# One program block for three phases, layer norms in parts, and a new order inside the local layers

**Profile.** How to read it: one execution, slowest core, us unless ns; L and a number is a source line. 1 busy time by engine, 2 the same in 40 slices (tenths; PEclk the granted TensorE clock), 3 DMA queues, 4 the chain that set the end, 5 groups by cost and what they waited for, 6 DMA issues and landing times.

```text
span 290.7 us, 6834 instructions; the slowest of 8 cores (280.0 to 290.7 us)
## 1 busy us (share of the span) xinstructions
PE 256.5 (88%) x2507; PEld 170.6 (59%) x2507; DVE 203.5 (70%) x444; ACT 169.7 (58%) x451; POOL 177.9 (61%) x188
## 2 busy tenths in 40 slices
PE   5999689999999999999779789788899799888883
PEld 5678475455455555458445457665675465666772
DVE  2525967978988979337788869769567879886222
ACT  2543205765766655740364778766857958966640
POOL 8002901979999858960697868947427939874200
PEclk9999966999999999999989999999999999999999
DMA  6994000000000000000011011010101010110000
GB/s 159 234 311 181 1 0 2 1 2 3 0 2 2 0 3 3 2 2 2 0 36 36 2 37 39 6 34 2 36 2 37 1 38 2 36 43 1 2 18 19
DMA packets 4256, 9.76 MB, mean 34 GB/s; under 512 B 880, under 2 KB 1808, under 8 KB 3968
## 3 DMA queue, kind: packets, MB, share of 16 engines
q1 hardware_dynamic: 4224, 9.33, 12.1%
HBM read 6.41 MB, written 0.29 MB: 23 GB/s over the span
## 4 chain that ended last, share of the span: by engine, by line
PE 22%; DVE 14%; ACT 10%; issue 5%; ACTq 0%; DVEq 0%
PE bank_a L1182 5%; ACT local_probs L1334 4%; DVE local_rot L1401 2%; PE bank_t L1189 2%; PE bank_sc L1204 2%; PE bank_f L1263 2%; PE bank_p L121 2%; DVE local_ssq L1404 2%; PE bank_ol L1227 2%; DVE local_newton L1417 2%; DVE local_neg_max L1437 1%; PE bank_p L1213 1%; ACT L1369 1%; PE bank_f L1273 1%; PE bank_a L1236 1%
## 5 line engine op out<-in xcount | busy, mean ns | idle before, releaser
L743 ACT ACTIVATE probs<-bank_s 128x464 f32<-128x464 f32 x80 | 42.9, 556 | 17.0 <-PE bank_s L634 13.3
L776 DVE TENSOR_REDUCE max_part<-bank_m 116x1 f32<-116x512 f32 x80 | 51.1, 674 | 2.1 <-PE bank_m L605 1.8
L931 POOL TENSOR_TENSOR sums<-sums,probs 128x580 f32<-128x580 f32 x28 | 39.6, 1415 | 4.0
L1535 POOL TENSOR_TENSOR local_probs<-local_probs,local_rsum 128x512 f32<-128x512 f32 x20 | 21.2, 1061 | 26.7 <-DVE local_rsum L1442 26.6
L1334 ACT ACTIVATE local_probs<-bank_sc,local_neg_max 128x128 f32<-128x128 f32 x80 | 28.2, 371 | 15.4 <-DVE local_neg_max L1437 15.4
L1182 PE MATMUL bank_a<-ffn,rows_hT 128*128 128x512 f32 x60 | 31.3, 620 | 4.7 <-DVE local_rot L1401 3.9
L605 PE MATMUL bank_m<-k,q 128*116 128x512 f16 x80 | 32.4, 410 | 3.1 <-DVE max_part L776 3.1
L931 POOL TENSOR_TENSOR sums<-probs 128x580 f32<-128x580 f32 x16 | 22.6, 1413 | 19.5 <-ACT probs L743 18.4
L633 PE MATMUL bank_s<-q,k 128*128 128x116 f16 (+1 forms) x128 | 32.2, 293 | 0.3 <-ACT probs L743 0.3
L634 PE MATMUL bank_s<-q,k 128*128 128x116 f16 (+1 forms) x128 | 31.9, 291 | 0.0
L1520 POOL TENSOR_TENSOR local_rot_sin<-local_qk,rope_l 128x256 f32<-128x256 f32 x40 | 29.3, 758 | 3.3 <-ACT local_qk L1303 3.3
(11 more groups left out here) (209 smaller groups left out, 590.3 us busy)
## 6 DMA issues: line engine op xcount, KB each, us to landing
ffn<-in_ffn SPq DMA_DIRECT2D x2, 1668.0 KB, 16.9
v_mix<-v_now SPq DMA_DIRECT2D x20, 128.0 KB, 2.4
mla_vo<-in_mla_vo SPq DMA_DIRECT2D x1, 644.0 KB, 7.6
rope<-in_rope SPq DMA_DIRECT2D x1, 640.0 KB, 18.4
early<-in_early SPq DMA_DIRECT2D x1, 322.0 KB, 5.4
x<-in_x_own SPq DMA_DIRECT2D x1, 320.0 KB, 3.3
mla_qk<-in_mla_qk SPq DMA_DIRECT2D x1, 260.0 KB, 6.4
wmod<-in_wmod SPq DMA_DIRECT2D x1, 256.0 KB, 6.5
```

Source lines behind the costliest of these rows:

```text
L743: act.activation(out, of, ACT.Exp).then_inc(exp_done, 1)
L776: dve.tensor_reduce(max_part[0:T, u % 2, t, j:j + 1], bank_m[(u * MAXIMA + i) % NMB][0:T, :], AX.X, ALU.max, negate=True).then_inc(max_fre ...
L931: pool.tensor_tensor(sums[:, u % 2, n, :], before, probs[:, t, :], ALU.add).then_inc(sum_step, 1)
L1535: pool.tensor_tensor(probs[:, t.two, h], probs[:, t.two, h], rsum[:, t.two, h, :, None].to_broadcast([P, PAIRS, P]), ALU.mult).then_inc(p_ ...
```

**Starting point.**

| of the kernel before | |
|---|---|
| median of 3 runs | 291.99 us |
| the profiled execution's own time | 292.47 us |
| its span, slowest core (core 0) | 290.7 us |
| spans of the 8 cores | 280.0 to 290.7 us |
| TensorE matmul busy | 256.5 us, 88% of the span |
| VectorE busy | 203.5 us, 70% |
| GpSimd busy | 177.9 us, 61% |
| ScalarE busy | 169.7 us, 58% |

**Computes.**

```python
mod = (silu(c) @ wmod).reshape(B, 6, 1, -1)
sa, ca, ga, sb, cb, gb = (mod[:, n] for n in range(6))
# ga and gb keep their sign, and their size is at least 0.25
h = layernorm(x) * (1 + ca) + sa
x = x + ga * attention(h, W_DQ, b_DQ, ...)       # q, k, v from latents of 32, softmax over 1024 keys
h = layernorm(x) * (1 + cb) + sb
x = x + gb * local_layers(h, ...)

def local_layer(x):                              # two of these
    q, k, v = split(shift_token(x) @ wqkv)
    q, k = rotary(l2norm(q) * qs, l2norm(k) * ksc)
    x = x + softmax_in_windows(8 * q @ k.T) @ v @ wo
    h = layernorm(shift_token(x)) * lg + lb
    a, g = split(h @ w1 + b1)
    return x + (a * gelu(g)) @ w2 + b2
```

**Change tried.**

- All three phases are put into one program block, so nothing stops all engines between them. Each dependence across a former border gets a semaphore of its own, and the PSUM banks of the phases are allotted in a new order.
- The first layer norm is done by groups: own tiles first, then the other four. SiLU of c is computed as c / (1 + exp(-c)), with the exponential on ScalarE and the rest on VectorE, so ScalarE needs no table but the one with exponential and logarithm. The wait for early data, the turning of tiles, `repeat_weights` and the spare matmuls change places.
- The last stack is projected and added in three parts (tile 0; tiles 1 and 2; tiles 3 and 4). VectorE makes the normalised and modulated rows of a part in two fused operations per tile; before, it normalised, and GpSimd multiplied and added for all tiles but the first. The parts after the first are stages in the order of the layers.
- The shift of the feed-forward bias moves from the heads to the layers. The layer norm's gain is no longer multiplied into w1 by GpSimd, but is one more factor in the VectorE operation that makes `hn`. The rotary tables of the second layer are made later in the heads.
- 12 and 14 spare matmuls at the two former borders go away; the first phase has 23 instead of 13 ahead of the query projection.
- Nearly every number in the planned times of the layers changes, most by less than 3. The head table stays as it was, but for the output parts and the shift.

```diff
-            def deviations():
-
-                var, raw, half, prod = (newton[:, i, :] for i in range(4))
-                dve.wait_ge(stat_done, 2 * NX)
-                dve.tensor_scalar(var, mv[:, :, 1], EPS, None, ALU.add)
-                dve.wait_ge(rstd_raw, 1)
+            def deviations(k):
+
+                cols = slice(GROUPS[k].start, GROUPS[k].stop)
+                var, raw, half, prod = (newton[:, i, cols] for i in range(4))
+                dve.wait_ge(stat_done, 2 * GROUPS[k].stop)
+                dve.tensor_scalar(var, mv[:, cols, 1], EPS, None, ALU.add)
+                dve.wait_ge(rstd_raw, k + 1)
                 dve.scalar_tensor_tensor(out=half, in0=raw, scalar=-0.5, in1=raw, op0=ALU.mult, op1=ALU.mult).then_inc(rstd_step, 1)
-                dve.wait_ge(rstd_step, 1)
+                dve.wait_ge(rstd_step, 3 * k + 1)
                 dve.tensor_tensor(prod, half, var, ALU.mult).then_inc(rstd_step, 1)
-                dve.wait_ge(rstd_step, 2)
-                dve.scalar_tensor_tensor(out=rstd[:, :], in0=prod, scalar=1.5, in1=raw, op0=ALU.add, op1=ALU.mult).then_inc(rstd_step, 1)
-
-            def normalise():
-                dve.wait_ge(rstd_step, 3)
-                for i in range(NX):
+                dve.wait_ge(rstd_step, 3 * k + 2)
+                dve.scalar_tensor_tensor(out=rstd[:, cols], in0=prod, scalar=1.5, in1=raw, op0=ALU.add, op1=ALU.mult).then_inc(rstd_step, 1)
+
+            def modulation():
+
+                dve.wait_ge(exp_done, 1)
+                dve.tensor_scalar(den[:, 0:1], exp_c[:, :], 1.0, None, ALU.add).then_inc(silu_step, 1)
+                dve.wait_ge(silu_step, 1)
+                dve.reciprocal(den[:, 1:2], den[:, 0:1]).then_inc(silu_step, 1)
+                dve.wait_ge(silu_step, 2)
+                dve.tensor_tensor(g.silu_c[:, :], ec("ct"), den[:, 1:2], ALU.mult).then_inc(silu_step, 1)
+
+            def normalise(k):
+                dve.wait_ge(rstd_step, 3 * k + 3)
+                for i in GROUPS[k]:
...
             statistics(0)
+            deviations(0)
+            normalise(0)
+            modulation()
             statistics(1)
-            deviations()
-            normalise()
+            deviations(1)
+            normalise(1)
...
-            act.wait_ge(early_in, 16)
-            act.activation(g.silu_c[:, :], ec("ct"), ACT.Silu).then_inc(silu_done, 1)
             act.preload_act_table_set(EXP_LN)
 
-            def deviations():
+            def modulation():
+                act.wait_ge(early_in, 16)
+                act.activation(exp_c[:, :], ec("ct"), ACT.Exp, scale=-1.0).then_inc(exp_done, 1)
+
+            def deviations(k):
+                cols = slice(GROUPS[k].start, GROUPS[k].stop)
                 act.wait_ge(eps_set, 1)
-                act.wait_ge(stat_done, 2 * NX)
-                act.activation(lnv[:, :], mv[:, :, 1], ACT.Ln, bias=g.eps[:, 0:1]).then_inc(var_ln, 1)
-                act.wait_ge(var_ln, 1)
-                act.activation(newton[:, 1, :], lnv[:, :], ACT.Exp, scale=-0.5).then_inc(rstd_raw, 1)
+                act.wait_ge(stat_done, 2 * GROUPS[k].stop)
+                act.activation(lnv[:, cols], mv[:, cols, 1], ACT.Ln, bias=g.eps[:, 0:1]).then_inc(var_ln, 1)
+                act.wait_ge(var_ln, k + 1)
+                act.activation(newton[:, 1, cols], lnv[:, cols], ACT.Exp, scale=-0.5).then_inc(rstd_raw, 1)
...
+            deviations(0)
+            modulation()
             modulation_columns()
-            deviations()
-            repeat_weights()
+            deviations(1)
             modulate(0, slice(0, 448), bank_xt[0], 4)
             modulate(1, slice(448, OWN), bank_xt[1], LT)
             modulate(2, slice(OWN, S), bank_xt[2], NX)
+            repeat_weights()
...
-            keep_warm(pe, g, bank_k[0], 8)
+            keep_warm(pe, g, bank_k[0], 17)
+            pe.wait_ge(early_in, 16)
+            turn(0)
             modulation_columns()
-            keep_warm(pe, g, bank_k[0], 5)
-            turn(0)
+            keep_warm(pe, g, bank_k[0], 4)
             turn(1)
+            keep_warm(pe, g, bank_k[0], 2)
             down_queries()
             absorb()
             down_keys()
-            keep_warm(pe, g, bank_xt[0], 12)
...
-PARTS = (range(0, 3), range(3, LT))
+PARTS = ((range(0, 3), range(3, LT)), (range(0, 1), range(1, 3), range(3, LT)))
...
             def queries(u, j):
+                if u == 0:
+                    pe.wait_ge(g.wq_lo, 4)
                 bank_q.wait_free(pe, ("query", u, j))
                 pe.matmul(bank_q.data[:, 0:width(j)], g.wq[:, u, :], g.cq[:, QSPLIT[j]], start=True, stop=True).then_inc(bank_q.full, 1)
 
             def max_scores(u, i):
                 t, j = i // 2, i % 2
                 pe.wait_ge(q_hi, QUERY_TURN[u, t // 4])
+                if u == 0 and i < 2:
+                    pe.wait_ge(g.k_lo, i + 1)
+                if u == 0 and i == 2:
+                    pe.wait_ge(g.k2_done, 1)
...
-            keep_warm(pe, g, bank_m[0], 14)
...
+            def deviations(i):
+                tiles = slice(PARTS[LAST][i].start, PARTS[LAST][i].stop)
+                act.wait_ge(stat_done, 2 * tiles.stop)
+                act.activation(lnv[:, tiles], g.mv2[:, tiles, 1], ACT.Ln, bias=g.eps[:, 0:1]).then_inc(var_ln, 1)
+                act.wait_ge(var_ln, i + 1)
+                act.activation(raw[:, tiles], lnv[:, tiles], ACT.Exp, scale=-0.5).then_inc(rstd_raw, 1)
+
+            g.raw_deviations = deviations
+            deviations(0)
...
+            def rows_of(i):
+
+                add_output(LAST, i)
+                part = PARTS[LAST][i]
+                tiles = slice(part.start, part.stop)
                 if i == 0:
-                    bank_q.wait_read(dve, ("output", LAST[0], 0))
+                    bank_q.wait_read(dve, ("output", LAST, 0))
                 else:
-                    dve.wait_ge(last_add, 1)
-                done = 2 * PARTS[i].start
-                for t in PARTS[i]:
+                    dve.wait_ge(last_add, i)
+                for t in part:
                     dve.bn_stats(stats[:, t, :], g.x[:, t, :]).then_inc(stat_done, 1)
-                for n, t in enumerate(PARTS[i]):
-                    dve.wait_ge(stat_done, done + n + 1)
+                for n, t in enumerate(part):
+                    dve.wait_ge(stat_done, 2 * part.start + n + 1)
                     dve.bn_aggr(g.mv2[:, t, :], stats[:, t, :]).then_inc(stat_done, 1)
-
-            def deviations():
-
-                dve.wait_ge(stat_done, 2 * LT)
-                dve.tensor_scalar(var[:, :], g.mv2[:, :, 1], EPS, None, ALU.add)
-                dve.wait_ge(rstd_raw, 1)
-                dve.scalar_tensor_tensor(out=half[:, :], in0=raw[:, :], scalar=-0.5, in1=raw[:, :], op0=ALU.mult, op1=ALU.mult).then_inc(rstd_step, 1)
-                dve.wait_ge(rstd_step, 1)
-                dve.tensor_tensor(prod[:, :], half[:, :], var[:, :], ALU.mult).then_inc(rstd_step, 1)
-                dve.wait_ge(rstd_step, 2)
-                dve.scalar_tensor_tensor(out=g.rstd2[:, :], in0=prod[:, :], scalar=1.5, in1=raw[:, :], op0=ALU.add, op1=ALU.mult)
+                dve.wait_ge(stat_done, 2 * part.stop)
+                dve.tensor_scalar(var[:, tiles], g.mv2[:, tiles, 1], EPS, None, ALU.add)
+                for t in part:
+                    dve.scalar_tensor_tensor(out=g.r[:, t, :], in0=g.x[:, t, :], scalar=g.mv2[:, t, 0:1], in1=g.mod[:, 2, :],
+                                             op0=ALU.subtract, op1=ALU.mult).then_inc(centred, 1)
+                dve.wait_ge(rstd_raw, i + 1)
+                dve.scalar_tensor_tensor(out=half[:, tiles], in0=raw[:, tiles], scalar=-0.5, in1=raw[:, tiles], op0=ALU.mult, op1=ALU.mult).then_inc(rstd_step, 1)
+                dve.wait_ge(rstd_step, 3 * i + 1)
+                dve.tensor_tensor(prod[:, tiles], half[:, tiles], var[:, tiles], ALU.mult).then_inc(rstd_step, 1)
+                dve.wait_ge(rstd_step, 3 * i + 2)
+                dve.scalar_tensor_tensor(out=g.rstd2[:, tiles], in0=prod[:, tiles], scalar=1.5, in1=raw[:, tiles], op0=ALU.add, op1=ALU.mult).then_inc(rstd_step, 1)
+                dve.wait_ge(rstd_step, 3 * i + 3)
+                for t in part:
+                    dve.wait_ge(centred, t + 1)
+                    dve.scalar_tensor_tensor(out=g.r[:, t, :], in0=g.r[:, t, :], scalar=g.rstd2[:, t:t + 1], in1=g.mod[:, 1, :],
+                                             op0=ALU.mult, op1=ALU.add).then_inc(g.rows_ready, 1)
...
-            deviations()
+                     gate0=lambda: gate(0), gate1=gates, invert=invert, divide=divide, add=lambda stack, i: add_output(stack, i) if stack < LAST else None))
+            rows_of(0)
+            g.rows_of = rows_of
...
-            def gain_up(l):
-
-                bank_q.wait_read(pool, ("shift", l))
-                w1 = g.ffn_col(l, "w1")
-                pool.tensor_tensor(w1, w1, g.ffn_col(l, "lng").to_broadcast([P, 2 * FPAD]), ALU.mult)
-
```

(97 more changed lines are left out.)

181 lines of the change are left out of this document (85 added, 96 removed).

**Effect.** The edit saved 2.7% of the run time.

The changed kernel takes 284.01 us (median of 4 runs, 283.15 to 284.05) against 291.98 us (median of 4, 290.73 to 292.03): the ratio is 0.973, with a 95% interval from 0.970 to 0.977, or 8.0 us less. The profiled execution took 284.05 us; its slowest core, core 3, has a span of 282.3 us.

A forecast was written before the change was run, and what follows sets the result against it. TensorE was taken to set the pace of the heads, with waits on VectorE and ScalarE chains at both borders. The sum was 292.0 - 3.2 - 3.2 + 1.0 - 1.0 = 285.6 us, range 281.0 to 289.5 us.

The forecast's parts named there:

- The first border: First phase to heads: 2.4 us wait before the first query product falls away, plus normalising own tiles first; together 3.2 us gain.
- The heads keep their length.: The eight heads, paced by TensorE, were predicted to take as long as before, so no gain or loss there.
- said to cost next to nothing: Gain factor and bias shift, as changed, were predicted to cost next to nothing; no term in the sum.
- The second border: Last division to first layer projection: 7.2 us becomes an estimated 4 us with one tile handled alone, a gain of 3.2 us.
- The give-back: First tiles of the layers: VectorE repeats Newton steps per part and makes rows GpSimd helped with, costing 1 us.
- the new order: New order of the layers: not derivable from the rows, taken as 1 us gain, uncertain by 3 us either way.
- The rival: Without 26 spare matmuls TensorE's clock falls near borders: two falls cost 5 us, order 2 us, ending at 292.6; no separate chance.

**Why the prediction held, and where its terms were wrong.**

The forecast was 285.6 us with a range from 281.0 to 289.5; the kernel took 284.0. The direction, the range and the size held, but the mechanism was in good part another, and that the sum came within 1.6 us is luck. From slowest core to slowest core the first border brought 5.3 us instead of 3.2 and the heads 4.5 instead of nothing; against that, from the first projection on, 4.7 us were lost where the sum had zero net. The errors cancelled.

**The main cause.** The gain of 8 us comes from two parts of the change that take half-clock time of TensorE (1.2 instead of 2.4 GHz) off the slowest cores: the bias shifts leave the first head, and the first phase is reordered. The kernel before with only the bias shifts left out took 288.3 us instead of 291.9, and with the new first phase besides it took 282.9 us, with all its stops between the phases in place. Both of these kernels leave the shifts out altogether, while the changed kernel (284.0 us) does them in its layers. Before, the slowest core ran 34.5 us at half clock up to its last division, the slowest core after 15.6 us; the fastest core gained only 0.9 us (280.0 to 279.1).

**The first border, forecast at 3.2 us.** The prediction read the 2.4 us between the last keys and the first query product of the slowest core as the price of the stop, and added 0.8 us for the layer norm by groups. But TensorE was not waiting for the keys: for 2.1 of the 2.4 us it still ran the 12 spare matmuls at the end of the phase, which took 3.81 us at half clock and 2.84 on another core, and the product followed 0.3 us after them. On the six cores that had no late start it came 0.3 us after the keys. On the slowest core the product came 5.3 us sooner (26.3 to 21.1 us); between two cores that had no late start 0.9 us (core 2 before, core 6 after: 20.8 to 19.9). A stop put back there, without spare matmuls ahead of it, delayed it by 1.4 us in the median of the cores. The step that failed was to cost the border on core 0 as if it were typical: two of the eight cores had been at half clock until 24 us, which the profile's 1.00 hides and the durations show (3.78 us for a key projection that took 1.99 on another core). The new first phase removes that: in five kernels that have it, full clock was there by 16.1 us on all 40 profiled cores (on seven of them it fell once more at 21 to 23 us, for 3.4 us), and in three kernels with the old one 4 of 24 cores had it back only at 23 or 24 us. Which of its edits does it is open. It is not the longer run of spare matmuls at the start: put alone into the kernel before it gave 1.3 us, barely clear of the noise, and left a core that had full clock back only at 23.1 us, and taken out of the changed kernel it cost nothing (284.6 us).

**"The heads keep their length."** This failed outright: from 107.2 to 102.7 us on the slowest core. The bias shifts, said to cost next to nothing, are 24 one-column matmuls; a set of 12 takes 1.47 us at full clock and 2.69 at half, and in the first head they stood in front of the maxima rows, which the first scores wait for, just as the clock fell. Those rows came 17.9 us after the first query product on the slowest core and come 12.4 us after it now. In the changed kernel the same matmuls run in the layers, at 135 and 137 us of the slowest core, between other work; what they cost there was not measured alone. The Trainium skill, page "TensorE: Matmul & The Clock Gate", section "LDWEIGHTS (loading the stationary operand)", has the time of a weight load go by its 128 columns. The trace agrees in so far as the weight loads of a set, 128 columns each, took 1.42 of its 1.47 us at full clock, though only one column moved per matmul, and that is 122 ns for each (1.47 us / 12).

**The second border, forecast at 3.2 us.** Right: the gap from the last division to the first projection went from 7.2 to 3.9 us, with 4 us forecast for that chain. But the layers behind it gave all of it back: from the last division to the end the slowest core takes 158.5 us instead of 157.1.

**The give-back, forecast at 1.0 us, and the new order, forecast to bring 1.0.** With the planned times of before the changed kernel took 285.0 us: the order brought 1.0 us by the times and 0.4 us by the ratios, which is not clear of the noise. The give-back was mis-sized. From the first projection to the end the slowest core takes 154.6 us instead of 149.9, so 4.7 us are lost where the sum had zero net, and the lead of 3.3 us is more than gone. With the old order one cause can be seen: on a core with the same single fall of the clock in the layers as before the change, VectorE makes the rows of tiles 3 and 4 between 133.4 and 137.0 us, in front of the normalisation of tile 0's q and k, which so comes 14.7 us after the last division instead of 12.5. Before, GpSimd did two of the three passes over these rows. In the new order the same rows still stand in front of it, from 133.8 to 136.8 us on the slowest core, and the step comes 12.9 us after the last division: tile 0's lead is gone by then in both orders. How the rest divides between the shifts, now in the layers, and one more clock fall there was not tried.

**The rival, a clock that falls more often at the borders.** It did not win, but it is real. With a stop of all engines put back at the first border the changed kernel took 289.4 us, and most of the 5.3 us lie in the layers, where its slowest core stood at half clock for 13.7 us at a stretch. The 14 spare matmuls that the change removed stood right ahead of this place, but they were not put back alone, so what they would do is open.

**What to carry to other kernels.**

Where the metric is the slowest of several cores, compare the cores first: here the cores of one program differed by 10.7 us (280.0 to 290.7), more than either border's wait on one core (2.4 and 7.2 us), and the difference was TensorE's clock. Before a wait is put down to a stop, see what each engine did in it: here 2.1 of 2.4 us were spare matmuls at half clock. Check the clock by the duration of a matmul that occurs on every core, not by the clock column alone. Keep small matmuls, even those of one column, out of stretches that feed a waiting chain, and before moving work to another engine ask what that engine does next: a first tile that is 3.3 us early gains nothing if its next step queues behind the rows of the last tile.

**What the runs showed of the hardware that was not expected.**

- The granted clock of a profile reads 1.00 ahead of a core's first clock record. On core 0 of the kernel before the window from 15 to 20 us says 1.00, while the matmuls in it took 1.5 to 1.9 times as long as on core 2.
- Eight cores with one program met different clocks: in the kernel before, full clock first came between 4.8 and 24.3 us, and a fall in the first head lasted 3.4 us on three cores and 10.2 us on five.
- The falls were longer where the bias shifts lay in them. In the kernel before, the five falls of 10.2 us held them; with the shifts left out, the falls in the first head lasted 3.4 or 6.8 us, none 10.2; in the changed kernel, which has no bias shifts there either, 3.4 us on one core and 6.8 us on seven.
- Where the clock falls in the layers hangs on work far ahead of it: with one stop 100 us earlier the first fall came 9.9 to 10.2 us after the last division on all eight cores, instead of 14.4 to 14.7 us after it on seven cores, and on four cores it was 13.7 us long instead of 3.4.
